# First mixture: the running lists of tokens per expert, kept for two halves of the tokens on 128 partitions

**Profiler page.** How to read it: one execution, slowest core, us unless ns; L and a number is a source line. 1 busy time by engine, 2 the same in 40 slices (tenths; PEclk the granted TensorE clock), 3 DMA queues, 4 the chain that set the end, 5 groups by cost and what they waited for, 6 DMA issues and landing times.

```text
span 630.5 us, 12781 instructions
## 1 busy us (share of the span) xinstructions
PE 472.8 (75%) x4947; PEld 308.6 (49%) x4947; DVE 400.1 (63%) x1098; ACT 274.3 (43%) x538; POOL 259.7 (41%) x312
## 2 busy tenths in 40 slices
PE   4976999854108899697786898874669999888872
PEld 1653444533005788644342344442447787666630
DVE  2677455669816775355664565865699877888712
ACT  1245656531103215315543665742454555555503
POOL 4513242222073130205546451265550477677723
PEclk9979999985558899989997999986779999999968
DMA  8990000020692000430000000010113122440041
GB/s 304 417 367 6 4 3 3 3 51 19 210 209 62 1 3 2 158 128 2 2 1 2 3 2 3 12 31 30 39 64 100 56 68 87 139 149 37 38 151 67
DMA packets 20141, 47.78 MB, mean 76 GB/s; under 512 B 5264, under 2 KB 9232, under 8 KB 19216
## 3 DMA queue, kind: packets, MB, share of 16 engines
q1 hardware_dynamic: 16496, 39.57, 18.8%
q0 software_dynamic: 3584, 7.38, 3.4%
HBM read 30.66 MB, written 16.14 MB: 74 GB/s over the span
## 4 chain that ended last, share of the span: by engine, by line
PE 52%; DVE 20%; ACT 8%; issue 7%; DMA 6%; POOL 5%; SPq 1%; POOLq 0%; ACTq 0%; DVEq 0%
PE big L757 12%; PE one L737 7%; PE one L757 5%; PE big L567 5%; ACT pool L1416 4%; PE big L548 3%; PE one L584 3%; DVE PT L976 2%; POOL xd L1726 2%; DMA pool<-xw,few 2%; PE one L485 2%; DVE pool L1080 2%; DVE pool L1083 2%; DVE stats L866 1%; PE big L835 1%
## 5 line engine op out<-in xcount | busy, mean ns | idle before, releaser
L1671 POOL TENSOR_SCALAR veps<-mv 128x2 f32<-128x2 f32 (+1 forms) x36 | 8.8, 244 | 203.2 <-DVE mv L869 191.7
L757 PE MATMUL big<-poolr 128*128 128x512 f32 (+1 forms) x216 | 73.2, 421 | 19.9 <-issue 13.6
L1736 POOL DMA_INDIRECT y<-qs,few x56 | 61.5, 1099 | 17.2 <-issue 15.0
L969 DVE TENSOR_REDUCE mx<-big 128x16 f32<-128x1024 f32 x32 | 39.1, 1223 | 46.0 <-PE big L548 45.9
L1416 ACT ACTIVATE pool<-qs,constants 128x512 f32<-128x512 f32 x96 | 61.0, 709 | 6.4 <-DVE qs L944 6.4
L1615 ACT ACTIVATE pool<-big 128x512 f32<-128x512 f32 (+1 forms) x54 | 32.2, 599 | 63.8 <-PE big L757 61.3
L567 PE MATMUL big<-pool 64*64 64x512 f32 x384 | 52.6, 622 | 8.8 <-ACT pool L1416 5.3
L757 PEld LDWEIGHTS big<-poolr 128*128 128x128 f32 (+1 forms) x216 | 39.4, 191 | 32.1 <-issue 15.9
L1690 POOL TENSOR_SCALAR pool<-pool,constants 128x512 f32<-128x512 f32 x64 | 43.1, 698 | 29.0 <-PE big L548 28.4
L1451 ACT ACTIVATE PT<-big 128x1024 f32<-128x1024 f32 x32 | 32.7, 1021 | 34.9 <-PE big L572 34.9
L1278 DVE TENSOR_TENSOR pool<-pool,big 128x512 f32<-128x512 f32 (+1 forms) x54 | 36.8, 682 | 16.1 <-ACT pool L1615 15.9
(11 more groups left out here) (250 smaller groups left out, 1062.0 us busy)
## 6 DMA issues: line engine op xcount, KB each, us to landing
xd<-rl SPq DMA_DIRECT2D x1, 7540.0 KB, 36.6
w<-in_w_gu SPq DMA_DIRECT2D x1, 4416.0 KB, 20.9
PT<-xd SPq DMA_DIRECT2D x14, 260.0 KB, 3.0
pool<-in_w_down SPq DMA_DIRECT2D x1, 3072.0 KB, 18.1
w<-in_w_gu SPq DMA_DIRECT2D x1, 2816.0 KB, 10.0
vbd<-in_w_gu SPq DMA_DIRECT2D x7, 352.0 KB, 3.1
vbd<-y SPq DMA_DIRECT2D x4, 512.0 KB, 5.2
vbd<-in_w_gu SPq DMA_DIRECT2D x1, 1728.0 KB, 6.9
```

The lines of the kernel that those rows point to most:

```text
L757: last = mm(o, weights[a_], data[b_], start=start and i == 0, stop=stop and i == len(PASSES) - 1)
L969: v.tensor_reduce(mx[:, r % 2, :], slot_of[L, "m", r][:].rearrange("p (h k) -> p h k", h=H), X, ALU.max)\
L1736: g_.indirect_dma_start(out=y2, out_offset=bass.IndirectOffsetOnAxis(ap=dest[:, k, i:i + 1], axis=0), in_=yb[k % 2][:, i, :], in_offset=No ...
```

**Starting point.**

| what | before |
|---|---|
| time, median of 3 | 632.4 us |
| profiled execution: its time, its span | 632.38 us, 630.5 us |
| VectorE busy over the span | 400.1 us (63%) |
| TensorE busy over the span | 472.8 us (75%) |
| first list starts, on VectorE | 133.96 us |
| `choose_experts(2)`, on the chain | 148.17 to 150.94 us |
| layer norm statistics of the last `x0` group, end | 152.08 us |
| fourth list: first MAX8 starts, last one's result is used | 165.05, 170.51 us |
| first gather of rows starts, on GpSimd | 171.64 us |
| first transposes of gathered rows, on TensorE | 189.78 us |

**Computes.**

```python
NUM_EXPERTS = 64; TOP_K = 8; HIDDEN = 128; INTER = 96; CAPACITY = 32
logits = (x @ gate_w.T).astype(jnp.float32)
probs = jax.nn.softmax(logits, axis=-1)
topk_p, topk_i = jax.lax.top_k(probs, TOP_K)
topk_p = topk_p / jnp.sum(topk_p, axis=-1, keepdims=True)
flat_e = topk_i.reshape(-1)
onehot = jax.nn.one_hot(flat_e, NUM_EXPERTS, dtype=jnp.int32)
pos_all = jnp.cumsum(onehot, axis=0) - 1
pos = jnp.take_along_axis(pos_all, flat_e[:, None], axis=1)[:, 0]
...
dispatch = dispatch.at[flat_e, pos].set(x_rep, mode='drop')     # pos < CAPACITY only
g = jax.nn.silu(jnp.einsum('ech,eih->eci', dispatch, w_gate))
u = jnp.einsum('ech,eih->eci', dispatch, w_up)
y = jnp.einsum('eci,ehi->ech', g * u, w_down)
```

**Modification.** The 544 keys of an expert become two rows of 288 (32 + 256): partitions 0 to 63 hold the 64 experts for the tokens of the first batch half, partitions 64 to 127 for those of the second. The lists lie in `rlbuf`, which is otherwise the source of a transfer that fills `xd` with zeros at the start, so `keys_in` waits for that transfer (`prefill`). After the fourth chunk TensorE puts the two lists of an expert side by side (64 x 64, in PSUM), and VectorE takes the 32 largest of them (`first_of_both`). In VectorE's program the first list moves from step 7 to step 8, behind `choose_experts(2)`, the second from step 8 to step 9; ScalarE's `exp_logits(2)` and `keys_in(2)` move from step 9 to step 10, behind its copy of the last transposed group.

```diff
--- before.py
+++ after.py
@@ -220,7 +220,9 @@
         v0, sm0, qT0, kT0 = (pv(8192 + i * 2048, 2048) for i in range(4))
 
         lg, rep, ex0, wn = (pv(12288 + i * 1024, 1024).rearrange("p (n e) -> p n e", e=E0) for i in range(4))
-        found8 = [pv(i * (CAP + CW), CAP + CW)[0:E0] for i in range(2)]
+        found8 = [rlbuf[:, i * (CAP + HCW):(i + 1) * (CAP + HCW)] for i in range(2)]
+        best = rlbuf[0:E0, 2 * (CAP + HCW):2 * (CAP + HCW) + CAP]
+        both = rlbuf[0:E0, 2 * (CAP + HCW) + CAP:2 * (CAP + HCW) + 3 * CAP]
         xg = pv(9216, 3072).rearrange("p (n c) -> p n c", c=D + E0)
         xdT = pv(12288, 2048)
         hs = pv(14336, 1536).rearrange("p (n i) -> p n i", i=I0)
@@ -671,16 +673,25 @@
                 pe.wait_ge(S("moe.sel"), c + 1)
                 o = take(pe, "one", ("moe.kT", c), "moe.keys", c + 1)
                 for i in range(G):
-                    last = nc.tensor.transpose(o[0:E0, i * P:i * P + P], rep[:, c * G + i, :], cst["ident"])
+                    for u in range(2):
+                        r = slice(T * u, T * u + T)
+                        last = mm(o[r, i * T:i * T + T], rep[r, c * G + i, :], cst["ident"][r, r], start=True, stop=True,
+                                  skip_group_check=True)
                 last.then_inc(S("moe.kT_psum"), 1)
 
             def moe():
 
                 turn_keys(NC - 1)
                 pe.wait_ge(S("moe.listed"), NC)
+                o = take(pe, "one", "moe.both", "moe.best", 1)
+                for u in range(2):
+                    last = mm(o[0:E0, u * CAP:u * CAP + CAP], cst["ident"][:, u * E0:u * E0 + E0], found8[0][:, 0:CAP], start=True, stop=True,
+                              skip_group_check=True)
+                last.then_inc(S("moe.both_psum"), 1)
+                pe.wait_ge(S("moe.best"), 1)
                 o = take(pe, "one", "moe.tok", "moe.toks", 1)
                 for j in range(4):
-                    last = mm(o[32 * j:32 * j + 32, 0:16], found8[0][:, 0:CAP], cst["pick"][0:E0, 16 * j:16 * j + 16],
+                    last = mm(o[32 * j:32 * j + 32, 0:16], best, cst["pick"][0:E0, 16 * j:16 * j + 16],
                               start=True, stop=True, skip_group_check=True)
                 last.then_inc(S("moe.tok_psum"), 1)
 
@@ -952,6 +963,11 @@
                     if ch == 0:
                         dve.wait_ge(S("attn.e_psum"), pairs_done("x0", 11))
                     choose_experts(ch)
+                    if ch == 2:
+                        dve.wait_ge(S("prefill"), 16)
+                        link(v.memset(found8[0][:, 0:CAP], 0.0))
+                        first_tokens(0)
+                        expert_weights(0)
                 elif L == "ffn":
                     choose_two(ch)
 
@@ -1031,14 +1047,8 @@
                         for j in EARLY["DVE"].get(e, ()):
                             unit(j)
                     if L == "x0" and "moe" in SEQ:
-                        if e == 7:
-                            dve.wait_ge(S("x.m_psum"), NP * XORD["x0"] + 12)
-                            link(v.memset(found8[0][:, 0:CAP], 0.0))
-                            first_tokens(0)
-                        elif e == 8:
-                            expert_weights(0)
+                        if e == 9:
                             first_tokens(1)
-                        elif e == 9:
                             expert_weights(1)
                         elif e == 10:
                             first_tokens(2)
@@ -1083,6 +1093,18 @@
                         link(v.match_replace(old, new[:, i:i + 8], old, 0.0))
                 last.then_inc(S("moe.listed"), 1)
                 dve.wait_ge(S("moe.listed"), c + 1)
+
+            def first_of_both():
+
+                dve.wait_ge(S("moe.both_psum"), 1)
+                old = slot_of["moe.both"][0:E0, 0:2 * CAP]
+                for i in range(0, CAP, 8):
+                    last = v.max(best[:, i:i + 8], old)
+                    if i + 8 < CAP:
+                        link(last)
+                        link(v.match_replace(both, best[:, i:i + 8], old, 0.0))
+                        old = both
+                last.then_inc(S("moe.best"), 1)
 
             def expert_weights(g):
 
@@ -1177,6 +1199,7 @@
 
                 expert_weights(NC - 1)
                 first_tokens(NC - 1)
+                first_of_both()
                 dve.wait_ge(S("moe.tok_psum"), 1)
                 v.tensor_scalar(toks, slot_of["moe.tok"][:, 0:16], -1.0, float(NT), ALU.mult, ALU.add).then_inc(S("moe.toks"), 1)
                 dve.wait_ge(S("moe.toks"), 1)
@@ -1437,8 +1460,8 @@
                 if c >= 2:
                     act.wait_ge(S("moe.listed"), c - 1)
                 else:
-                    act.wait_ge(S("x.m_psum"), NP * XORD["x0"] + 12)
-                a(found8[c % 2][:, CAP:], slot_of["moe.kT", c][0:E0, :], ACT.Copy).then_inc(S("moe.keys"), 1)
+                    act.wait_ge(S("prefill"), 16)
+                a(found8[c % 2][:, CAP:], slot_of["moe.kT", c][:, 0:HCW], ACT.Copy).then_inc(S("moe.keys"), 1)
 
             def attention(L):
                 lin = L == "lin"
@@ -1505,7 +1528,7 @@
                             keys_in(1)
                         elif e == 8:
                             exp_logits(1)
-                        elif e == 9:
+                        elif e == 10:
                             exp_logits(2)
                             keys_in(2)
                     if L == "x1" and "ffn" in SEQ:
```

**Effect.** The edit saved 0.72% of the run time.

| | before | after |
|---|---|---|
| time, median of 6 runs each | 633.4 us (632.19 to 635.69) | 629.45 us (626.73 to 630.49) |
| after / before | | 0.9928, 95% interval 0.9904 to 0.9953 |
| profiled execution: time, span | 632.38, 630.5 us | 626.73, 624.9 us |
| first list starts | 133.96 us | 139.17 us |
| `choose_experts(2)` starts | 148.17 us | 136.33 us |

The account below looks back on a forecast made before the run. VectorE was taken to bound 134 to 170.5 us: lists save 7.4 us, the merge costs 1.9 plus 0.5, leaving 5.0; the new order gives part back, so 3.5 us saved, 628.9 us, range 626.9 to 630.9.

Parts of the forecast that it names:

- The sizes: VectorE's list instructions over 288 keys: MAX8 450 ns, MATCH_REPLACE8 440 ns; four lists cost 7.4 us less.
- The merge: After the fourth list: four MAX8 and three MATCH_REPLACE8 over 64 keys, 1.9 us, plus a TensorE round trip; 2.4 us.
- The round trip through TensorE: Part of the merge after the fourth list, forecast to add about 0.5 us.
- The merged list: End of VectorE's 30 us of work after the router's matmuls: stands at about 167 us, against 170.5 before.
- the router's matmuls: On TensorE after the transposes moved to about 134 us: take 1.97 us and end near 137 us.
- The order: Norm runs at once, transposes move to about 134 us, VectorE idles about 2 us; part of the 5.0 us is lost.
- ScalarE's copy: Copy of the third list's keys, now behind the last transposed group: the list may wait a few tenths.
- The step that failed: Between 134 and 170.5 us gathers and experts wait for the fourth list, so VectorE's saving should reach the end.
- The other side: List instructions on 128 partitions take as long as before: about 4 us slower, 636 us; chance of slower 0.04.
- the granted clock: Falling otherwise after the shift, it could move the time a microsecond either way.

**Why the prediction was right, and what it had wrong.**

The forecast was 628.9 us and 3.5 us saved, from 632.4; measured were 629.45 us against 633.4, with a ratio of 0.9928 (0.9904 to 0.9953), 4.6 us. The sizes of the instructions were right and so was the way, but one step between them and the end was wrong, and that the saving came out so near was in part luck.

**The main cause.** VectorE's list instructions got shorter, since 288 keys stand on a partition where 544 stood: MAX8 from 718 to 458 ns, MATCH_REPLACE8 from 700 to 443. With these lists and the merge in the old order the kernel took 0.9899 of the time before (627.57 against 633.56 us); with the new order and the old lists it took 1.0015 (633.94 us). But the saving reaches the end by way of transfers: the weights that are asked for behind VectorE's work (1728 KB, the vbd weights, at 161.7 instead of 166.4 us, 3072 KB, the down weights, at 167.1 instead of 170.9) land about 4 us earlier, and the gathered rows, for which TensorE waits, can be used 0.8 us behind that landing in both kernels. With the first of the two transfers alone asked for as late as before, and the lists and gathers left as in the new kernel, the first transposes were back at the time of the kernel before and the kernel took 633.38 us against 634.21, ratio 0.998. Three of the four lists stand ahead of that first request. They took 5.4 us less, and 4.7 of it is there at the request, the rest being the price of the new order; the fourth list and the merge stand behind it.

**The sizes.** Forecast at 450 and 440 ns, the instructions took 458 and 443; a list took 3.63 us, not 3.55. The merge was forecast at 2.4 us in all. It took 2.73, of which VectorE's seven instructions with their value loads 1.94, as forecast (1.9): from the end of the fourth list at 163.95 us to the token layout at 166.72 there are 2.77, of which 0.04 were there before too. The round trip through TensorE was the part that was too small (0.79 us instead of 0.5). The merged list was to stand at about 167 us and stood at 166.7, since the router's matmuls ended at 136.3 and not near 137. I had taken their 1.97 us from the trace of before, where TensorE had been idle for 5.88 us and its granted clock was 0.50, the lower of its two levels (1.2 GHz); now it had been busy up to them at 1.00 (2.4 GHz), and they took 1.10.

**The order.** That the norm runs at once and lets the transposes go at 134 us was right. So was that this gives part of the gain back, as far as the gathers: VectorE is idle for 1.4 us ahead of 136.33, where I had about 2, and with the old order put back the gathers started 0.7 us earlier. Whether that reaches the end is open. That ScalarE's copy might hold up the third list did not happen: it began at 150.51 us without idle time before it.

**The step that failed** was "the gathers and all of the experts wait for the fourth list, so what VectorE saves there should reach the end". The start of the gathers does wait for the list. The experts wait for gathered rows to land, and those land when the bulk transfers end, which follows the request for the vbd weights by 22.3 to 23.2 us in six traces. Without the merge, gathers and down weights were asked for 2.7 us earlier than in the new kernel, yet the rows were there only 0.8 us earlier, and the time did not measurably fall (ratio to before 0.9903, 0.9863 to 0.9943). The forecast held because the change moved the request for the first weights too, by 4.7 us: they wait for the last `expert_weights`, which ends earlier by the shorter lists before it. The prediction named no such request; that its shift came out near the shift of the gathers, 3.85 us, is the luck in it. The chain of waits had named this in the kernel before, as 13.88 us of "DMA pool<-xw,few" from 175.77 us on; I read past it, as a wait that would move as a whole.

**The other side**, that on 128 partitions the instructions would take as long as before, did not happen. That the granted clock may move a microsecond either way did: in the profiled pair 1.7 of the 5.6 us come from the last matmuls (7.13 us for 16, 8.83 before).

How much earlier the rows could be used with both transfers out of their way was not settled: with the down weights asked for after the first four gathers, those were there after 6.8 us, but two of the next four stood behind the weights, and the kernel took 637.6 us against 634.21.

**What to carry to other kernels.**

When a serial chain of one-row-per-item instructions leaves partitions empty, fold the row over them and merge at the end; here the length per partition set the time (718 ns for 544 keys on 64 partitions, 458 for 288 on 128), and a merge of 2.7 us bought 7.2 us of shorter lists (four of 3.63 for four of 5.42). Before counting such a saving to the end, look at what else is asked for at the point where the chain ends: here small transfers shared the DMA engines with bulk ones, and what counted was how much earlier the bulk was asked for: 4.7 us ahead of its request gave 4.2 us, and 2.7 us taken out behind it gave 0.8. An order change that comes with a size change is worth trying alone: here it carried nothing.

**What was not expected of the hardware.**

Gathers of 96 KB that land in 2.6 us by themselves hardly moved while a transfer of 3072 KB from another queue ran, and came in at its end. In the kernel after, 40 of their 768 packets ran from 167 to 182 us and 728 from 182 to 190. The transposes of the group concerned began 0.3 to 0.8 us behind the landing of the down weights in all seven traces (the two kernels and five variants), for requests from 163.8 to 177.9 us. In the stretch from 167 to 185 us the DMA engines of the kernel after were busy 0.98 of the time at 229 GB/s, where they had moved 359 GB/s in the first 30 us before the change. The Trainium skill ("DMA: Bandwidth & Descriptors", section "Issuing engines are not separate DMA queues") states that transfers started by ScalarE, SyncE or GpSimd all run on the same 16 DMA engines and interleave with each other. The traces agree, with an interleaving by packets and not by bytes: from 173 to 182 us of the kernel after 40 packets of the gathers ran beside 55 of the down weights, before the change 47 beside 64 (176 to 186 us), and with the vbd weights asked for later 70 beside 69 (176 to 187 us). A packet of the down weights held 33 KB (1.80 MB in 55) and one of the gathers 2 KB (1.57 MB in 768), so a gather of 48 packets was waited for 13.56 us. That the turns by packet are the cause is my reading; no run changed the size of the packets, and why not one packet of the gathers ran from 167 to 173 us is open.
